# Four graph layers: layer 0's weight and transposed features loaded first, three groups' masks broadcast by DMA and expanded on GpSimd, powers split from their shifts, the last two graphs' layer 3 one at a time

## The edit

- DMA queues: the layer 0 weight moves from ScalarE's queue to the head of SyncE's; the transposed features, the adjacency, the features and the transposed adjacency of the first group become four transfers; the constant matrices go ahead of the features, the convolution's weights ahead of the transposed adjacency, the batch norm vectors behind it.
- Masks: only the first group's 512 values go by row, comparison, TensorE and ScalarE; TensorE does this ahead of its first product. The other three come by DMA with a broadcast over 128 partitions (256 KB each in SBUF), and GpSimd turns each into the addend in one operation.
- GpSimd: the power and the shift of a norm become two steps (`root`, `shift_mean`); the shift is left out where VectorE applies the norm. `affine_forms`, ten small operations, moves behind the first powers of layer 0.
- Layer 3 and the norm behind layer 2 of the last two graphs are done graph by graph instead of as a pair, with another PSUM bank for the last; the output of each is stored alone.
- The step lists of TensorE, ScalarE, VectorE and GpSimd are reordered throughout.

```diff
+THIRD = [(0, 4), (4, 8), (8, 12), (12, 14), (14, 15), (15, 16)]
...
-        mask_bits = w_lo[0:1, 0:GRAPHS * P]
+        mask_bits = w_lo[0:1, 0:W]
...
+        mask_row = lin3_d[0:1, :].bitcast(I32)
...
-            return ps_1 if a == LAST[0] else ps_3
+            return {14: ps_1, 15: ps_r}.get(a, ps_3)
 
         def bank3(a):
 
-            return ps_0 if a == LAST[0] else ps_n if a >= GRAPHS - Q else ps_3
-
-        def mask_bank(g):
-
-            return (ps_2, ps_h, ps_n, ps_z)[g]
+            return {12: ps_n, 14: ps_0, 15: ps_z}.get(a, ps_3)
+
+        def mask_ints(g):
+
+            return mask_add[:, g * W:(g + 1) * W].bitcast(I32)
...
+        def by_vector(i, a):
+
+            return a < Q if i < 2 else i == 3 and a == GRAPHS - 1
+
+        def shifts_to(i, q):
+
+            pieces = FRONT if i < 2 else THIRD
+            return sum(a < q and not by_vector(i, a) for a, _ in pieces)
...
-            def load_part(g, first, last):
-                sp.dma_start(inputs[:, g, first:last + 1, :].rearrange("p k c -> p (k c)"),
-                             inputs_d[g * P:(g + 1) * P, first * W:(last + 1) * W]).then_inc(s_first[last], 16)
+            def load_part(kind):
+                sp.dma_start(inputs[:, 0, kind, :], inputs_d[0:P, kind * W:(kind + 1) * W]).then_inc(s_first[kind], 16)
+
+            def load_mask(g):
+                sp.dma_start(mask_ints(g), mask_d[:, g * W:(g + 1) * W].broadcast_to((P, W))).then_inc(s_masks_in[g], 16)
 
             def load(g):
                 sp.dma_start(inputs[:, g, :, :].rearrange("p k c -> p (k c)"), inputs_d[g * P:(g + 1) * P, :]).then_inc(s_in[g], 16)
 
 
-            load_part(0, XT, ADJ)
-            load_part(0, X, X)
-            load_part(0, ADJT, ADJT)
+            sp.dma_start(w0[:, :], w0_d).then_inc(s_w0, 16)
+            load_part(XT)
+            load_part(ADJ)
             sp.dma_start(matrices[:, 0:4 * P], matrices_d[:, 0:4 * P]).then_inc(s_matrices, 16)
+            load_part(X)
             sp.dma_start(staging[:, 0:U_IH_CONV * P], conv_d).then_inc(s_conv_w, 16)
+            load_part(ADJT)
+            sp.dma_start(vecs[:, :], vecs_d).then_inc(s_vecs, 16)
             sp.dma_start(matrices[:, 4 * P:4 * P + SE], matrices_d[:, 4 * P:4 * P + SE]).then_inc(s_w_se, 16)
             load(1)
+            load_mask(1)
             sp.dma_start(staging[:, U_IH_CONV * P:U_SUM * P], gates_d).then_inc(s_gates_w, 16)
             load(2)
-            sp.wait_ge(s_mask_bits, 1)
+            load_mask(2)
             load(3)
-
-
-            for a, b in BACK:
+            load_mask(3)
+
+
+            for a, b in THIRD:
...
-            def spread_mask(g):
-
-                if g == 0:
-                    pe.wait_ge(s_one_row, 1)
-                    pe.wait_ge(s_mask_bits, 1)
-                pe.matmul(mask_bank(g)[:, :], one_row[:, :], mask_bits[:, g * W:(g + 1) * W], start=True, stop=True).then_inc(s_maskps, 1)
+            def spread_mask():
+
+                pe.wait_ge(s_one_row, 1)
+                pe.wait_ge(s_mask_bits, 1)
+                pe.matmul(ps_2[:, :], one_row[:, :], mask_bits, start=True, stop=True).then_inc(s_maskps, 1)
 
             def spread_rows():
 
                 pe.wait_ge(s_rows_in, 16)
                 pe.wait_ge(s_one_row, 1)
                 pe.wait_ge(s_mask, 1)
-                pe.matmul(mask_bank(0)[:, 0:3 * P + SE], one_row[:, :].bitcast(F32), rows_in[:, :], start=True, stop=True).then_inc(s_rowsps, 1)
+                pe.matmul(ps_2[:, 0:3 * P + SE], one_row[:, :].bitcast(F32), rows_in[:, :], start=True, stop=True).then_inc(s_rowsps, 1)
...
-            interp(0, 2); interp(2, 4); scores(0, 2); spread_mask(0); scores(2, 4); spread_mask(1); turn_prob(0, 2)
-            spread_mask(2); attend(0, 2); turn_prob(2, 4); spread_rows(); attend(2, 4); spread_mask(3); aggregate(0, 2)
-            aggregate(2, 4); weigh1(0, 2); weigh1(2, 4); interp(4, 8); scores(4, 8); centred_weights(); turn_x2(0)
-            interp(8, 12); conv1(0); scores(8, 12); message(0); turn_prob(4, 8); taps(0, 0, 4); attend(4, 8); turn_v(0)
-            taps(0, 4, 6); taps(0, 6, 10); distance(0); turn_prob(8, 12); taps(0, 10, 16); attend(8, 12)
-            pass_messages(0); aggregate(4, 8); interp(12, 16); weigh1(4, 8); taps(0, 16, 26); aggregate(8, 12)
-            gates_x(0, 4); turn_x2(1); gates_nmp(0, 4); conv1(1); scores(12, 16); gates_conv(0, 4); taps(1, 0, 2)
-            taps(1, 2, 4); weigh1(8, 12); message(1); taps(1, 4, 12); turn_prob(12, 16); turn_v(1); taps(1, 12, 18)
-            distance(1); taps(1, 18, 22); turn_y(0, 4); attend(12, 16); pass_messages(1); taps(1, 22, 26); gates_x(4, 8)
-            turn_x2(2); gates_nmp(4, 8); aggregate(12, 16); conv1(2); gates_conv(4, 8); weigh1(12, 16); weigh3(0, 4)
-            message(2); taps(2, 0, 6); taps(2, 6, 10); taps(2, 10, 12); turn_v(2); taps(2, 12, 16); aggregate3(0, 4)
-            distance(2); taps(2, 16, 20); taps(2, 20, 26); turn_y(4, 8); pass_messages(2); gates_x(8, 12); turn_x2(3)
-            gates_nmp(8, 12); conv1(3); gates_conv(8, 12); weigh3(4, 8); taps(3, 0, 4); taps(3, 4, 8); aggregate3(4, 8)
-            message(3); taps(3, 8, 16); turn_y(8, 12); turn_v(3); taps(3, 16, 20); distance(3); taps(3, 20, 26)
-            pass_messages(3); weigh3(8, 12); gates_x(12, 14); gates_nmp(12, 14); aggregate3(8, 12); gates_conv(12, 14)
-            gates_x(14, 16); gates_nmp(14, 16); gates_conv(14, 16); turn_y(12, 14); weigh3(12, 14); turn_y(14, 16)
-            weigh3(14, 16); aggregate3(12, 14); aggregate3(14, 16)
...
+            spread_mask(); interp(0, 2); interp(2, 4); scores(0, 2); scores(2, 4); spread_rows(); turn_prob(0, 2)
+            attend(0, 2); turn_prob(2, 4); attend(2, 4); aggregate(0, 2); aggregate(2, 4); weigh1(0, 2); weigh1(2, 4)
+            interp(4, 8); scores(4, 8); centred_weights(); turn_prob(4, 8); turn_x2(0); attend(4, 8); interp(8, 12)
+            conv1(0); scores(8, 12); message(0); taps(0, 0, 4); taps(0, 4, 6); taps(0, 6, 10); taps(0, 10, 16)
+            turn_prob(8, 12); aggregate(4, 8); turn_v(0); attend(8, 12); weigh1(4, 8); distance(0); taps(0, 16, 26)
+            pass_messages(0); gates_x(0, 4); interp(12, 16); aggregate(8, 12); turn_x2(1); gates_nmp(0, 4); conv1(1)
+            gates_conv(0, 4); scores(12, 16); weigh1(8, 12); message(1); taps(1, 0, 2); taps(1, 2, 4); taps(1, 4, 12)
+            turn_prob(12, 16); turn_v(1); turn_y(0, 4); taps(1, 12, 18); taps(1, 18, 22); distance(1); taps(1, 22, 26)
+            attend(12, 16); pass_messages(1); gates_x(4, 8); turn_x2(2); gates_nmp(4, 8); gates_conv(4, 8); conv1(2)
+            weigh3(0, 4); aggregate(12, 16); message(2); aggregate3(0, 4); taps(2, 0, 6); taps(2, 6, 10); turn_y(4, 8)
+            turn_v(2); weigh1(12, 16); taps(2, 10, 12); distance(2); taps(2, 12, 16); taps(2, 16, 20); weigh3(4, 8)
+            pass_messages(2); gates_x(8, 12); turn_x2(3); taps(2, 20, 26); aggregate3(4, 8); conv1(3); gates_nmp(8, 12)
+            gates_conv(8, 12); taps(3, 0, 4); message(3); taps(3, 4, 8); turn_y(8, 12); taps(3, 8, 16); turn_v(3)
+            taps(3, 16, 20); weigh3(8, 12); distance(3); taps(3, 20, 26); pass_messages(3); aggregate3(8, 12)
+            gates_x(12, 14); gates_nmp(12, 14); gates_conv(12, 14); gates_x(14, 16); gates_nmp(14, 16)
+            gates_conv(14, 16); weigh3(12, 14); turn_y(12, 14); turn_y(14, 15); turn_y(15, 16); weigh3(14, 15)
+            weigh3(15, 16); aggregate3(12, 14); aggregate3(14, 15); aggregate3(15, 16)
...
-                act.dma_start(w0[:, :], w0_d).then_inc(s_w0, 16)
-                act.dma_start(mask_row, mask_d).then_inc(s_mask_in, 16)
+                act.dma_start(mask_row, mask_d[:, 0:W]).then_inc(s_mask_in, 16)
                 act.dma_start(rows_in[:, :], rows_d).then_inc(s_rows_in, 16)
-                act.dma_start(vecs[:, :], vecs_d).then_inc(s_vecs, 16)
...
-            def take_mask(g):
-                act.wait_ge(s_maskps, g + 1)
-                act.mul(mask_add[:, g * W:(g + 1) * W], mask_bank(g)[:, :], MASKED).then_inc(s_mask, 1)
+            def take_mask():
+                act.wait_ge(s_maskps, 1)
+                act.mul(mask_add[:, 0:W], ps_2[:, :], MASKED).then_inc(s_mask, 1)
 
             def take_rows():
                 act.wait_ge(s_rowsps, 1)
-                act.copy(rows[:, :], mask_bank(0)[:, 0:3 * P + SE]).then_inc(s_rows, 1)
+                act.copy(rows[:, :], ps_2[:, 0:3 * P + SE]).then_inc(s_rows, 1)
...
+                free(dve, s_rstd[i], pieces_to(i, b - slots(i)))
...
-                dve.wait_ge(s_mask, mid(b))
+                if a < Q:
+                    dve.wait_ge(s_mask, 1)
+                else:
+                    dve.wait_ge(s_mask_far, mid(b) - 1)
...
+            def expand_mask(g):
+
+                pool.wait_ge(s_masks_in[g], 16)
+                pool.tensor_scalar(mask_add[:, g * W:(g + 1) * W], mask_ints(g), 0, MASKED, ALU.is_equal, ALU.mult).then_inc(s_mask_far, 1)
...
-            def root_norm(i, a, b):
```

(89 more changed lines are left out.)

87 lines of the change are left out of this document (42 added, 45 removed).

## The computation

```python
x = _layernorm(x + _L0_gnn_ref(x, nodemask, adj, L0_gnn_W), axis=-1)
x = _layernorm(x + _L1_gnn_ref(x, adj, L1_gnn_weight, L1_gnn_bias), axis=-1)
x = _layernorm(x + _L2_gnn_ref(x, adj, ...), axis=-1)
x = _layernorm(x + _L3_gnn_ref(x, adj, L3_gnn_W, L3_gnn_b), axis=-1)

# layer 0: attention over the nodes of one graph
intermediate = einsum('bsh,hd->bsd', x, W)
s = einsum('bsd,btd->bst', intermediate, x) * adj
out0 = einsum('bst,bth->bsh', softmax(where(mask[:, None, :], s, -1e30)), x)
# layer 1
out1 = adj @ (x @ weight) + bias
# layer 2: a convolution of 17 taps over the nodes, and messages between near nodes, into a GRU
h = bn2(conv17(relu(bn1(conv1x1(xc)))));  x_conv = relu(h + xc)
A = exp(-dist(x @ w_se.T + b_se)) * adj;  x_nmp = A @ relu(x @ w_msg.T + b_msg)
out2 = GRU(concat([x_conv, x_nmp]), x)
# layer 3
out3 = relu(norm_adj @ (x @ W.T + b))       # norm_adj: adj scaled by degree**-0.5 on both sides
```

## The kernel as it stood

| what | value |
|---|---|
| time, median of 3 | 152.59 us (152.45 to 152.66) |
| the profiled execution: its time, its span on the slowest core | 152.34 us, 150.5 us |
| spans of the 8 cores | 147.8 to 150.5 us |
| TensorE matmul | 124.6 us, 83% |
| VectorE | 90.8 us, 60% |
| ScalarE | 81.4 us, 54% |
| GpSimd | 79.2 us, 53% |

### Profiler output for the unedited kernel

One profiled execution on the slowest core, in us unless ns is written; L12 is line 12 of the kernel. 1 busy time (PEld: TensorE's weight loads), 2 busy tenths in 40 slices (PEclk: granted clock), 3 DMA queues, 4 the chain that ended last, 5 costly groups with the idle time before them and its releaser, 6 DMA issues.

```text
span 150.5 us, 2704 instructions; the slowest of 8 cores (147.8 to 150.5 us)
## 1 busy us (share of the span) xinstructions
PE 124.6 (83%) x805; PEld 108.4 (72%) x805; DVE 90.8 (60%) x330; ACT 81.4 (54%) x189; POOL 79.2 (53%) x161
## 2 busy tenths in 40 slices
PE   0097949779999999999999999999999999982510
PEld 0064528436998998899997889998889999971400
DVE  0124353898798934578787059737449686597561
ACT  3015661249795498854367980633968075851702
POOL 7005029712899870695067648266082876235422
PEclk9999999999999999999999999999999999999555
DMA  2999993000000000000000000000000100100102
GB/s 55 197 302 307 326 360 131 2 0 0 7 2 0 4 0 0 0 0 7 0 0 0 0 0 4 0 2 0 0 7 8 64 0 4 68 2 0 72 0 70
DMA packets 2466, 7.52 MB, mean 50 GB/s; under 512 B 530, under 2 KB 915, under 8 KB 1939
## 3 DMA queue, kind: packets, MB, share of 16 engines
q1 hardware_dynamic: 2160, 7.28, 15.3%
q10 hardware_dynamic: 292, 0.08, 0.3%
HBM read 6.31 MB, written 1.05 MB: 49 GB/s over the span
## 4 chain that ended last, share of the span: by engine, by line
PE 69%; issue 10%; POOL 7%; DMA 5%; DVE 4%; ACT 2%; DVEq 0%; POOLq 0%; ACTq 0%
PE ps_n L385 6%; PE ps_n L387 6%; PE ps_n L386 6%; DMA w<-in_w 5%; PE ps_r L385 4%; PE ps_r L386 4%; PE ps_r L387 4%; POOL rstd L1171 4%; PE ps L445 3%; PE ps L452 2%; PE ps L513 2%; PE ps L434 2%; PE ps L616 2%; PE ps_h L385 1%; PE ps_z L387 1%
## 5 line engine op out<-in xcount | busy, mean ns | idle before, releaser
L1171 POOL TENSOR_TENSOR rstd<-var,half 128x4 f32<-128x4 f32 (+1 forms) x20 | 17.9, 895 | 23.7 <-DVE var L867 15.7
L792 ACT ACTIVATE x<-res,shift,rstd 128x128 f32<-128x128 f32 x38 | 15.8, 491 | 10.3 <-POOL shift L1177 10.3
L385 PE MATMUL ps_n<-h_hi,w_hi 128*128 128x256 f32 x72 | 21.1, 293 | 0.3 <-issue 0.3
L387 PE MATMUL ps_n<-h_hi,w_lo 128*128 128x256 f32 x72 | 20.5, 285 | 0.0
L386 PE MATMUL ps_n<-h_lo,w_hi 128*128 128x256 f32 x72 | 20.5, 285 | 0.0
L385 PEld LDWEIGHTS ps_n<-h_hi,w_hi 128*128 128x128 f32 x72 | 13.6, 189 | 1.0 <-issue 1.0
L386 PEld LDWEIGHTS ps_n<-h_lo,w_hi 128*128 128x128 f32 x72 | 13.6, 189 | 0.1
L387 PEld LDWEIGHTS ps_n<-h_hi,w_lo 128*128 128x128 f32 x72 | 13.6, 189 | 0.0
L852 DVE BATCH_NORM_STATS2 stats<-res 128x6 f32<-128x128 f32 x48 | 10.7, 281 | 0.4
L1199 POOL TENSOR_TENSOR h_lo<-h,h_hi 128x512 fp32r<-128x512 f32 x3 | 4.2, 1397 | 11.9 <-ACT h_hi L726 11.9
L385 PE MATMUL ps_r<-h_hi,w_hi 128*128 128x264 f32 x32 | 9.7, 302 | 0.0
(11 more groups left out here) (267 smaller groups left out, 400.4 us busy)
## 6 DMA issues: line engine op xcount, KB each, us to landing
inputs<-in_inputs SPq DMA_DIRECT2D x3, 1024.0 KB, 17.4
staging<-in_conv SPq DMA_DIRECT2D x1, 1152.0 KB, 12.5
out<-x SPq DMA_DIRECT2D x3, 256.0 KB, 2.0
staging<-in_gates SPq DMA_DIRECT2D x1, 576.0 KB, 14.9
inputs<-in_inputs SPq DMA_DIRECT2D x1, 512.0 KB, 6.7
inputs<-in_inputs SPq DMA_DIRECT2D x2, 256.0 KB, 8.6
matrices<-in_matrices SPq DMA_DIRECT2D x1, 256.0 KB, 8.9
out<-x SPq DMA_DIRECT2D x2, 128.0 KB, 1.8
```

Of the source, the lines that this page charges most:

```text
L385: pe.matmul(ps, wh, hi, start=start, stop=False)
L387: return pe.matmul(ps, wl, hi, start=False, stop=stop)
L792: act.activation((col2 if i == 0 else col)(out, q), (col2 if i < 2 else col)(src, q), ACT.Identity, bias=shift[i][:, j:j + 1], scale=rstd[ ...
L1171: pool.tensor_tensor(rstd[i][:, c], var[i][:, c], half[:, 0:b - a], ALU.pow).then_inc(s_rstd[i], 1)
```

## On the chip

Run time went up by 0.98%.

| | before | changed |
|---|---|---|
| time, median | 152.52 us (6 runs) | 153.88 us (6 runs, 153.38 to 154.42) |
| ratio to before | | 1.0098, 95% interval 1.0069 to 1.0128 |
| profiled execution: time, span of the slowest core | 152.34, 150.5 us | 154.25, 152.5 us |

One of the six runs of the kernel before fell into the chip's slower state (162.07 us), and every ratio is that of the means of the fast runs alone.

The account below looks back on a forecast made before the run. TensorE was taken as the limit from about 33 us to the last gates at 134 us. The terms, 2.1 + 2.0 - 1.5 + 0.7 = 3.3 us less, gave 149.3 us, range 147.0 to 152.2.

Parts of the forecast that it names:

- The first matmul 2.1 us earlier: Front: with weight and transposed features loaded first, the first matmul was estimated at 5.5 us, about 2.1 us less.
- The masks off the path: Front: mask spreads leave the path (0.74 and 0.72 us of TensorE, 0.60 us of ScalarE), third and fourth gone: 2.0 us less.
- 1.5 us given back by GpSimd: GpSimd before layer 1's first power: affine forms and mask expansion add over 4 us, partly filled by second-group work; 1.5 us loss.
- The tail 0.7 us shorter: Tail: layer 3's power for graphs 8 to 11 moves forward, against two more powers for single graphs; net 0.7 us less.
- The middle moves with the front: About 33 to 134 us: front savings should move the whole middle, and the end, if nothing new starves TensorE.
- The slower outcome: Late GpSimd affine forms and expansions delay layer 1's norms and low weight parts over 5 us, idling TensorE: 153.6 us; chance 0.11.

## Review

### Why the prediction was wrong

The prediction was 149.3 us, with 147.0 to 152.2 us as its range; the changed kernel took 153.88 us, 0.98% slower than before (0.69 to 1.28%).

**The main cause: TensorE's clock.** The change leaves TensorE waiting from 29.0 to 30.7 us for the second group's probabilities, and with that wait the chip grants it half the clock, 0.50 (1.2 GHz), from 30.1 to 37.0 us, most of which it is busy without a pause: the second group's attention product took 2.05 us there and 1.05 us in the kernel before. Every core of the changed kernel shows such a fall between 27 and 37.3 us; it begins in the wait or up to 2.5 us behind its end, and on two cores is about half as long. The slowest core of the kernel before has 1.00 there. Four products that nobody reads, put into the two waits (two behind the first group's last attention product, two behind the centred weights), took the changed kernel to 151.78 us, 0.999 of the kernel before, with everything else unchanged, and held the clock at 1.00 from 20 to 45 us on six of eight cores. The kernel before itself ran 0.3 us faster in those runs, so this is 1.6 to 1.8 us of gain and not the full distance from 153.88 us; it is the whole loss against the kernel before. The same four products in the kernel before gave nothing (1.0013, interval 0.9989 to 1.0037). The first pair alone gave about 0.3 us, so on the slowest core most hangs on the second wait. The Trainium skill says in TensorE: Matmul & The Clock Gate, The HAM clock gate, that the throttled state is the default and activity releases it. The trace agrees: the 0.50 follows on the wait, and on the profiled core it stays away where the wait is filled.

**The second cause: GpSimd's list.** It is what keeps the changed kernel from the forecast gain, and shows only once the clock is held. With the four products in place VectorE stood 1.14 us for the second group's mask expansion on GpSimd; with the list freed as well (vectors loaded as before, affine forms first, tap sum behind both bias additions) that wait was gone on six of the eight cores and the kernel took 149.73 us, 2.05 us less.

The two causes in the stretch from the first aggregation of layer 1 to the first tap of the convolution, on the eight cores of each profiled execution:

| kernel | us in the stretch |
|---|---|
| before | 14.3 |
| before, with the four products | 13.5 to 13.6 on six cores, 13.91, 14.57 |
| changed | 19.5 to 19.9 on six cores; 18.82 and 18.94 on the two with the shorter fall |
| changed, GpSimd's list freed | 18.9 to 19.2 on seven cores, 17.40 |
| changed, with the four products | 17.4 on the six cores without a fall; 18.28 and 18.47 on the two with one |
| changed, both | 15.1 to 15.7 on seven cores, 16.99 |

The products take 2.2 us off the changed kernel's stretch and 0.8 us off the same stretch of the kernel before, so of the 5.2 us that the change adds about 1.4 us go with the fall of the clock. The freed list takes another 2.1 us or so off, and about 1 us is the attention product that moved there. Some 0.6 us stay unexplained.

**A row of its own, the rate before the first release.** Until about 25 us the rows of the profiled cores run at the slower rate even where the granted clock is shown as 1.00: four products of 128 columns took 1.20 us in the first aggregation of the kernel before and 1.19 us in that of the changed one, and 0.68 us behind the first pair of unread products, which TensorE had worked through from 16.9 to 20.1 us without a wait. Here the products' own rows show the slower rate and the clock column does not. By the same section of the Trainium skill (TensorE: Matmul & The Clock Gate) a stretch of work begins at the slower rate; these rows agree.

**Step by step:**

- *The first matmul 2.1 us earlier, through weight and transposed features first.* This step failed. The weight now lands 1.8 us after its issue, not 6.9 us, but the first product of the layer starts at 7.65 us instead of 7.63 us: it now waits for the transposed features (3.24 us, ended by their DMA). Over all eight cores it starts at 7.02 us on average, before at 6.88 us. In the first two of the forty slices of the span the core received 32 and 182 GB/s, before 55 and 197 GB/s; the transposed features came no sooner for being a transfer of their own. The prediction had read the one wait that ended last, and not the other that ended just before it: before, the 512 KB with the transposed features landed 6.7 us after an issue at 0.73 us, at about 7.4 us.
- *The masks off the path, 2.0 us less.* Right in kind and a little small: the first aggregation starts at 20.56 instead of 22.91 us, 2.35 us earlier, with no help from the loads; over all eight cores it is 19.34 instead of 21.80 us.
- *1.5 us given back by GpSimd, with the second group's probabilities, moved up, filling part of the hole.* This step failed, in size and in kind. From the first aggregation to the first tap of the convolution the changed kernel needs 19.57 instead of 14.33 us, 5.24 us more, of which about 1 us is work that moved there. The mask expansion takes 1.95 us and not the 1 us estimated; it and the affine forms hold GpSimd until 29.15 us, when layer 1's powers come, 2.3 us behind their variance. The probabilities filled no hole: TensorE waits 1.70 us for them on every core, and the clock falls with that wait. The prediction counted waits as lost time only, and put what a wait costs afterwards at nothing.
- *What GpSimd's list costs by itself.* With the vectors loaded as before, the affine forms first and the tap sum behind both bias additions, the changed kernel came to 1.0052 of the kernel before (1.0008 to 1.0096), 0.4 to 0.7 us less than without, and the two intervals overlap. With the four unread products as well it took 149.73 us, 2.05 us less than with the products alone. So GpSimd's list is the second limit, mostly hidden behind the first. That 149.73 us lies near the prediction's 149.3 us is no success of its sum, which counted 2.1 us for the first matmul that never came.
- *The tail 0.7 us shorter.* Right: 16.11 instead of 16.74 us from the last gate product to the end. The power for graphs 8 to 11 runs at 134.56 us, ahead of that product, where it stood at 137.18 us before, and the extra powers for the single graphs cost less than that gained.
- *The middle moves with the front.* Right in the main: 96.26 us from the first tap to the last gate product, before 96.52 us, so the front's loss went to the end almost undiminished. The attention product of about 1 us had left the middle, though, so this stretch does its remaining work some 0.8 us slower.
- *The slower outcome, 153.6 us with a chance of 0.11, if the late affine forms and expansions delay layer 1 and the low weight parts by over 5 us.* The time was nearly right and the mechanism half so: the list is worth about 2 us in the stretch, less than the 5 us asked for, and the fall of the clock, which the prediction did not have, makes up the rest. That the number came close is luck.

**What stays open.** Putting the second group's attention back behind the first group's conversion made the kernel 155.93 us, with the granted clock at 1.00 in the front of its slowest core; that order loses for another reason, 99.7 instead of 96.3 us between first tap and last gate product, which was not pursued. Moving only the affine forms to the head of GpSimd's list gave 156.36 us; there the vectors land at 17 us and the first power then waits for them. The second pair of unread products was not tried without the first. The three parts of the change were not timed each by itself.

### What to carry to other kernels

Before a reorder is priced, look at the granted clock of the stretch behind each wait of TensorE: a wait that the list leaves just ahead of dense work can cost its own length and then, as here, that work at half rate, and unread products in the wait are a cheap test for it, with the same products in the old kernel as control. When a transfer is moved to the front, look for the second one that its consumer needs and where that lands. An operation that fills an engine's idle time at the start is not free to move when its input is moved too. And when one limit is removed, look for the next: here GpSimd's list was worth half a microsecond before the clock was held and two after.

### What the runs showed of the hardware

- A granted clock of 0.50 need not cost time where TensorE has slack. Two cores of the kernel before show 0.50 from 14 to 27 us, and from the first aggregation to the first tap they need 14.3 us like the other six. (They are slower than these only from about 25 us on: up to there the others run their products no faster, though their clock is shown as 1.00; the first four aggregation products took 1.19 or 1.20 us on all eight.) The changed kernel's time at 0.50 up to 37 us, in which TensorE is busy nearly throughout, goes with 1.6 us of its time (153.35 us with the second wait left empty, 151.78 us with it filled).
- A wait does not always bring the fall. With GpSimd's list freed and the four products in place, one core still waited 2.07 us for the probabilities and its clock stayed at 1.00 from 21 to 45 us; the wait of 1.70 us in the changed kernel went with a fall on all eight.
- A VectorE operation can be held up by GpSimd with no semaphore between them. The changed kernel's norms, by their line:

```profile
L889 DVE TENSOR_SCALAR x<-res,mv,rstd x8: 331/342/1303, 20.1 to 31.8; 128x128 f32<-128x128 f32 x8
```

  The columns are the shortest, median and longest in ns. The long one ends at 22.85 us, 0.09 us behind GpSimd's tap sum (21.50 to 22.76 us); with the tap sum moved away the first four norms took 1.81 instead of 2.78 us from start to end. The Trainium skill says in SBUF — State Buffer, Who interferes with whom, that a VectorE operation in a two-port mode and a GpSimd operation contend for one port pair, which the first takes for its whole instruction while the other blocks; the trace agrees with it.
- On GpSimd the comparison and product of 512 int32 values per partition took 1.95 us, while a sum of two tensors of 512 float32 values took 1.26 us.
